# The first q cosine term on VectorE instead of ScalarE and GpSimd

### What does this kernel compute?

```python
qkv = x @ c_attn_w.T + c_attn_b
q, k, v = jnp.split(qkv, 3, axis=2)
q, k, v = (heads(q), heads(k), heads(v))
q_lat = q @ q2l_w.T + q2l_b
k_lat = k @ kv2l_w.T + kv2l_b
q_lat = q_lat * cos + _rotate_half(q_lat) * sin
k_lat = k_lat * cos + _rotate_half(k_lat) * sin
q_for_k = q_lat @ wqk_w.T + wqk_b
att = jnp.einsum('bhql,bhkl->bhqk', q_for_k, k_lat) * L ** (-0.5)
att = jax.nn.softmax(jnp.where(causal[None, None], att, -jnp.inf), axis=-1)
```

### What was edited?

The list of terms that go to ScalarE and GpSimd becomes empty. The q cosine term of chunk 0 is then made on VectorE by the instruction at L1338, from PSUM, as the other three q terms are. ScalarE's copy (L1137) and GpSimd's product (L696) no longer exist, and the q matmul of chunk 1 waits for VectorE's reading of the bank in place of ScalarE's.

```diff
--- before.py
+++ after.py
@@ -155,7 +155,7 @@
 GATHER_ON_ACT = ()
 SHIFT_ON_ACT = ((2, 0),)
 Z_ON_POOL = False
-FIRST_ON_POOL = (('q', 0, 0),)
+FIRST_ON_POOL = ()
 PARTS_ON_PE = False
 Q_LO_ON_PE = False
 D_AT = (-7.278, -6.274)
```

### What does the profiler show before the change?

The page is one execution under the profiler, slowest core; times in us unless marked ns, Lnnn a source line. Parts: engine busy times, 40 slices in busy tenths (PEclk is TensorE's granted clock), DMA queues, the critical chain, the costliest instruction groups (busy, mean ns, idle before and its releaser), DMA issues.

```text
span 123.1 us, 3108 instructions; the slowest of 8 cores (121.3 to 123.1 us)
## 1 busy us (share of the span) xinstructions
PE 109.7 (89%) x1168; PEld 69.8 (57%) x1168; DVE 92.0 (75%) x222; ACT 68.8 (56%) x148; POOL 49.2 (40%) x58
## 2 busy tenths in 40 slices
PE   5999768685979699999999999999999999888990
PEld 4785444532226464557555656666655686676880
DVE  1686598896899979999699859997873534367751
ACT  1222316711624599966597847746677988525340
POOL 2341743400799868998940000198000094010000
PEclk9999999998599999999999999999999999999998
DMA  3889422538795515134233000000000000000101
GB/s 91 175 224 262 152 88 77 168 80 191 147 239 196 185 63 171 45 128 148 81 105 106 1 0 5 3 1 5 0 1 6 1 3 5 0 5 0 43 0 43
DMA packets 8976, 9.98 MB, mean 81 GB/s; under 512 B 1057, under 2 KB 7521, under 8 KB 8961
## 3 DMA queue, kind: packets, MB, share of 16 engines
q1 hardware_dynamic: 7754, 8.97, 25.9%
q10 hardware_dynamic: 1208, 0.82, 2.3%
HBM read 3.61 MB, written 0.26 MB: 31 GB/s over the span
## 4 chain that ended last, share of the span: by engine, by line
PE 79%; DVE 8%; ACT 6%; issue 4%; POOL 1%; DVEq 0%; POOLq 0%
PE bank L984 14%; PE bank L964 14%; PE bank L914 9%; PE bank L1060 6%; PE bank L772 4%; DVE partial L1385 4%; PE bank L855 4%; PE bank L961 3%; PE bank L927 3%; PE bank L789 3%; PE bank L924 3%; PE bank L903 2%; PE bank L992 2%; PE bank L1090 1%; PE bank L942 1%
## 5 line engine op out<-in xcount | busy, mean ns | idle before, releaser
L1385 DVE TENSOR_REDUCE partial<-bank 128x1 f32<-128x512 f32 (+2 forms) x72 | 44.7, 683 | 5.4 <-PE bank L914 4.5
L1211 ACT ACTIVATE probs<-bank 128x512 f32<-128x512 f32 (+2 forms) x80 | 40.2, 564 | 13.1 <-PE bank L964 12.6
L964 PE MATMUL bank<-qs_all,ks_all 97*128 97x256 f16 (+3 forms) x192 | 26.5, 246 | 0.0
L914 PE MATMUL bank<-ks_all,qs_all 96*128 96x256 f16 (+1 forms) x64 | 18.0, 341 | 2.1 <-issue 1.2
L984 PE MATMUL bank<-probs,vg 128*9 128x256 f32 (+3 forms) x384 | 19.0, 327 | 0.0
L964 PEld LDWEIGHTS bank<-qs_all,ks_all 97*128 97x128 f16 x192 | 15.0, 97 | 6.3 <-issue 1.7
L984 PEld LDWEIGHTS bank<-probs,vg 128*9 128x9 f32 x384 | 8.1, 90 | 8.5 <-issue 3.0
L716 POOL TENSOR_TENSOR rope<-rope 128x512 f32<-128x512 f32 x9 | 11.4, 1268 | 2.9 <-DVE rope L1319 1.9
L914 PEld LDWEIGHTS bank<-ks_all,qs_all 96*128 96x128 f16 x64 | 5.7, 98 | 7.1 <-issue 1.8
L732 POOL TENSOR_SCALAR probs<-probs 128x256 f32<-128x256 f32 x4 | 3.4, 845 | 15.2 <-ACT probs L1211 15.2
L666 POOL TENSOR_TENSOR rstd<-rstd,power 128x2 f32<-128x2 f32 x6 | 4.2, 705 | 12.9 <-DVE rstd L1264 12.8
(11 more groups left out here) (132 smaller groups left out, 179.7 us busy)
## 6 DMA issues: line engine op xcount, KB each, us to landing
ks_all<-klat_hi SPq DMA_DIRECT2D x14, 128.0 KB, 2.3
in_parts<-qk_parts SPq DMA_DIRECT2D x6, 192.0 KB, 4.1
cos_sin<-in_cos_sin SPq DMA_DIRECT2D x2, 512.0 KB, 6.4
ks_all<-klat_lo SPq DMA_DIRECT2D x8, 128.0 KB, 2.3
qs_all<-qlat_hi SPq DMA_DIRECT2D x6, 128.0 KB, 2.4
pack_bits<-in_bits SPq DMA_DIRECT2D x1, 448.0 KB, 5.4
x_keys<-in_x_keys SPq DMA_DIRECT2D x3, 128.0 KB, 3.9
qs_all<-qlat_lo SPq DMA_DIRECT2D x3, 128.0 KB, 2.3
```

Source lines behind the costliest of these rows:

```text
L914: last = nc.tensor.matmul(job[:, h * w:(h + 1) * w], qs[g][0:PARTS, h0 + h, i * P:(i + 1) * P], ks[g][0:PARTS, h0 + h, k0:k0 + w], start=T ...
L964: last = nc.tensor.matmul(to[:, h, :], ks[g][0:SHIFT_ROW + 1, e * heads + h, j * P:(j + 1) * P], qs[g][0:SHIFT_ROW + 1, e * heads + h, q0: ...
L1211: nc.scalar.activation(probs[unit % RING][:, e * heads:(e + 1) * heads, 0:n], bank[S_BANKS[m % len(S_BANKS)]][:, 0:heads * n].rearrange("p ...
L1385: nc.vector.tensor_reduce(partial[:, g, h0:h0 + heads, half, slot:slot + 1].rearrange("p h o -> p (h o)"), job[:, 0:heads * w].rearrange(" ...
```

### What were the times without the change?

| what | us |
|---|---|
| median of 3 runs | 124.91 (124.57 to 125.17) |
| the profiled execution, its own time | 125.18 |
| its span on the slowest core (core 1) | 123.1 |
| span of the other cores | 121.3 to 122.9 |
| busy: TensorE matmuls | 109.7 (89%) |
| busy: VectorE | 92.0 (75%) |
| busy: ScalarE | 68.8 (56%) |
| busy: GpSimd | 49.2 (40%) |
| ScalarE's copy of the q cosine term, chunk 0 | 0.48, from 13.64 |
| TensorE's matmul of the q sum with wqk, chunk 0 | from 16.98 |
| TensorE's matmuls of chunk 1's k latents | 13.90 to 15.87 |

### What did the forecast say?

The prediction took a chain of short dependent steps linked by VectorE, 13 to 20 us, as the bound. Of 1.2 us gained at the key terms, 1.0 reaches the end: 124.91 - 1.0 = 123.9 us, between 123.1 and 125.0.

### Faster or slower?

New time over old: 0.9909, so faster.

The kernel after takes 123.76 us (median of 5 runs, 123.45 to 124.08); the kernel before, timed beside it on the same chip, 125.08 us (124.57 to 125.17). The ratio is 0.9909, with a 95% interval of 0.9886 to 0.9933: 1.14 us faster (125.08 x 0.0091), between 0.84 and 1.43; the two medians differ by 1.32 us. Timed again later the ratio was 0.9906 (0.9872 to 0.9939). Four executions timed for this document took about 137 us, with cores of one die at a mean granted clock of 0.83 to 0.95, and they are left out of every time and ratio here.

The account below looks back on a forecast made before the run.

Parts of the forecast that it names:

- The bound: Between 13 and 20 us the path is a chain of short dependent steps, with VectorE as its link.
- The wait: VectorE idles 1.45 us before the q add, until GpSimd's product ends at 15.43; a 0.48 us VectorE term replaces that product.
- The long add: VectorE's q add took 1.36 us, against 0.42 for the same shape at 19.62, as it overlapped GpSimd's k_lo subtraction.
- The step that was mis-sized: Add ends between 14.93 and about 15.9, middle 15.5; chunk 1 key terms start 1.2 us sooner, bounds 0.8 and 1.8.
- The cap: TensorE's second-chunk matmuls end at 15.87; the key sine term can't start before, capping the gain near 1.4 us.
- What is lost behind: After the key terms, transfers and formerly hidden waits take some of the 1.2 us, leaving 1.0 us at the end.
- The rival: TensorE's granted clock (0.74 over 28 to 32 us) stays low one stretch more: 125.6 us; slower by over 0.5%: chance 0.13.

### Why was the prediction right in direction and near in size?

The prediction was 123.9 us, 1.0 us faster; measured were 123.76 us and 1.14 us (0.84 to 1.43). The main cause: VectorE's q add of chunk 0 no longer waits 1.45 us for GpSimd's product, and so no longer runs into GpSimd's next operation, k_lo (the sum of the k terms less its half-precision copy k_hi), which had stretched it from 0.42 to 1.36 us. The add ends 1.79 us sooner, and of this 1.43 us reach the first scores. The moments of milestones such as this one are counted from the first matmul of the k latents on each core (the first k matmul), and are medians of 8 cores. What the prediction rested on, point by point:

**The bound.** It said that between 13 and 20 us the path is a chain of short steps with VectorE as its link. Shown: with ScalarE's copy and GpSimd's product still made but not waited for, the kernel is as fast as without them (ratio to before 0.988, against 0.991). With VectorE waiting for that product again, the first scores went back from 10.42 to 11.83 us (before 11.85). Work taken off an engine gave nothing; the wait taken off VectorE, with the stretch behind it, gave the time.

**The wait.** It said that VectorE idles 1.45 us for GpSimd's product, and that a 0.48 us term made by VectorE replaces it. Right: the add starts 0.95 us sooner, about 1.45 less that term.

**The long add.** It read the 1.36 us of the q add as a stretch by GpSimd's overlapping k_lo subtraction. Right. With the overlap alone taken away by one semaphore wait of GpSimd, and VectorE's wait left as it was, the add took 0.42 us, the k terms of chunk 1 started 0.94 us sooner and the kernel gained 1.07 us (0.71 to 1.43). In the whole change the add starts 0.95 us sooner and takes 0.84 us less, so the two parts are of like size. With GpSimd's product moved ahead of its sum, so that the wait was 0.46 us shorter but the add still overlapped a GpSimd operation, the add took 1.47 us, the k terms started only 0.35 us sooner, and no gain was clear of the spread (ratio 1.0008, 0.9972 to 1.0044).

The ends show the mechanism. In the kernel before, GpSimd's k_lo ends at 16.55 and VectorE's add at 16.83; with the product moved, GpSimd's sum ends at 16.47 and the add at 16.76; with ScalarE's copy and GpSimd's product made unread and still waited for, k_lo ends at 16.70 and the add at 16.98; in the kernel after, the sum ends at 15.56 and the add at 15.84. Each time the add ends 0.28 or 0.29 us after the GpSimd instruction that had started ahead of it, whatever its own start. A VectorE that only ran slower beside GpSimd would not end so; one that is held until GpSimd is through does. The other way round it is GpSimd that is held: its sum of chunk 0, started 0.04 us behind VectorE's addition, takes 1.78 us in place of the 1.27 us of its twin in chunk 1.

This is the exclusive lock that the Trainium skill describes ("SBUF — State Buffer", section "SBUF: two separate sides"): a VectorE operation with two SBUF inputs and a GpSimd operation that reads SBUF want the same port pair, and the one that starts first has it for its whole instruction. The traces agree in both directions, with the four pairs of ends for VectorE and the 1.78 us sum for GpSimd. VectorE's q terms read PSUM and one SBUF tensor, and beside the sum on GpSimd the sine term kept its 0.48 us.

**The step that was mis-sized.** It had the add end between 14.93 and 15.9 in the times of before, took the middle, 15.5, and forecast that VectorE's k terms of chunk 1 start 1.2 us sooner. The add ended at 15.04 on that scale (4.94 us after the first k matmul, which the core shown of before starts at 10.10) and the k terms started 1.65 us sooner. The middle was a hedge between two cases that a look at the order would have told apart: GpSimd's sum ends at 14.76, a quarter of a microsecond after the add is issued, and what GpSimd does next comes behind the add, not ahead of it. So the add was held by the sum alone and took 0.52 us in place of 0.42, though k_lo starts 0.14 us after the sum's end, before the add is through. (That gap of 0.14 us is no sign that the add held GpSimd: in the code k_lo waits for the sum, and the gap is the same with the product moved ahead, where the add was itself being held.) The late end of the range was too early as well: 15.9 is where k_lo would end, and the add had ended 0.28 us behind k_lo in the kernel before.

**The cap.** It said that TensorE's matmul of the k sine term limits the gain to near 1.4 us. Right: the sine term now starts 0.09 us behind that matmul, and 1.65 us at the start of the k terms became 1.44 at GpSimd's sum of them, and 1.43 at the first scores.

**What is lost behind.** It forecast that of 1.2 us 1.0 would reach the end, the rest going to transfers and to waits that were hidden. Of 1.44 us, 1.27 reached it in the profiles. The size of the loss fits, but by luck, since no transfer and no earlier start is seen to bring it. It lies between 22 and 43 us, where the way from the wqk matmul of group 1 to that of group 3 takes 19.84 us in the kernel after and 19.62 in the one before. It begins as a copy of ScalarE out of PSUM that starts 0.28 us later behind its matmul. It does not come from the earlier start: with ScalarE's copy and GpSimd's product made unread, the first scores are as early as in the kernel after, and the same way takes 19.62 to 19.66 us on all 8 cores. It took 19.62 to 19.66 us in all five kernels that have ScalarE's copy of the q cosine term, and 19.83 to 19.87 us in both profiles of the kernel after, the only one without it. So the 0.2 us goes with the missing ScalarE instruction; what holds the later copy was not found.

So the forecast of 1.0 us came near by two errors that partly cancel: the start of the k terms was put 0.45 us too low, and the cap, which stood beside the sum and was not in it, took 0.2 us of that back.

**The rival.** A longer stretch of low TensorE clock was the way to end slower, 125.6 us. It did not come: in the profile the cores of the kernel after were granted 0.998 to 1.000 in the mean. The 0.74 from 28 to 32 us belonged to one core of that profile of before, but such a core is no rarity: 12 of the 25 executions of before that were timed beside the experiments have at least one at 0.982 to 0.986, against one of the 9 of the kernel after. It does not explain the gain. The executions of before without such a core have a median of 125.11 us in both sets, where the kernel after took 123.76 and 123.94, and in the profiles the seven cores of before that were granted 0.997 or more end 112.17 us after the first k matmul (median), where those of after end at 110.92. Something like the rival was seen in another kernel: with GpSimd's product moved ahead, four of ten executions took 126.03 to 126.30 us, with the slowest core at 0.982 or 0.983.

### What carries over to other kernels?

Before work is moved to GpSimd, look at what VectorE does at that moment: operations of the two engines that both read two SBUF tiles did not run side by side here, and the later one paid for the rest of the earlier one, 0.94 us for a 0.42 us add. An operation that takes three times as long as its twin of the same shape, and ends just behind an instruction of the other engine, is a sign of that case. If the work has to stay, try ordering GpSimd's operation behind the short one. Here that one wait gave 1.07 us (0.71 to 1.43) in the timed runs, which can't be told from the 1.14 us of moving the work; in the profiles it gave 0.63 of 1.27 us.

### What did the runs show of the hardware?

- The held VectorE add ended a fixed time behind the GpSimd instruction ahead of it: 0.28 to 0.29 us in the four kernels above, for GpSimd instructions of 1.15 to 1.78 us.
- The held instruction is shown as busy, not as waiting: the add as 1.26 to 1.47 us in place of 0.42, GpSimd's sum as 1.78 us in place of 1.27, and GpSimd's product, where it started behind the add, as 0.87 us in place of 0.72.
- Small transfers that stack the operands set a spread between cores. The same 64 KB q_lo transfer of chunk 1 landed 3.1 to 4.8 us after its issue on the 8 cores of before and 3.4 to 4.2 us on those of after, and the first score matmul with 512 columns starts 0.1 to 0.6 us behind that landing. It starts 16.91 to 18.48 us after the first k matmul before, and 15.47 to 16.79 after. The two cores shown, in the answers on their transfers from 22 to 30 us, before and then after:

```profile
qs_all<-qlat_lo SPq DMA_DIRECT2D x1, 64.0 KB, 4.8
```

```profile
qs_all<-qlat_lo SPq DMA_DIRECT2D x1, 64.0 KB, 4.1
```

- With GpSimd's k_lo subtraction put behind the add, the first scores came between 10.94 and 12.89 us after the first k matmul, against 10.42 or 10.43 on 7 of 8 cores of the kernel after. The k_lo transfer was issued at 7.15 us in place of 6.48; that this is the cause was not shown.
